# A four-layer transformer on eight cores: expert operands prepared in another order, self attentions scaling their first output half earlier

### What does this kernel compute?

```python
def _moe(x, rw, rb, w1, b1, w2, b2):           # 8 experts, hidden 1024
    router_weights = jax.nn.softmax(xf @ rw + rb, axis=-1)
    topw, topi = jax.lax.top_k(router_weights, K)
    topw = jax.nn.softmax(topw, axis=-1)
    combine = jnp.zeros((T, E), xf.dtype).at[jnp.arange(T)[:, None], topi].add(topw)
    h = jax.nn.gelu(jnp.einsum('td,edf->etf', xf, w1) + b1[:, None, :], approximate=False)
    eo = jnp.einsum('etf,efd->etd', h, w2) + b2[:, None, :]
    return jnp.einsum('etd,te->td', eo, combine)

def _attn(...):                                # self attention: causal
    a = jax.nn.softmax(scores, axis=-1)
    o = jnp.einsum('bhqk,bkhd->bqhd', a, V).reshape(Bq, Sq, Dm)
    return o @ wo + bo
```

### What was edited?

The input is split ahead of the first expert, `rtw` follows `rtp` at once, and the second group of expert 1 uses fp32 operands as expert 0 does (no `w1s` for it). In the first and fourth layers' self attentions, `fin0` goes ahead of `te2`, `tro0` ahead of `te3`, and the half projection `wh` ahead of `av3`. In the third layer's (wide) one, `tro0` also precedes `av2`, and `wh` is cut in two, one piece ahead of `av3` and one behind. The second layer's self attention is as it was.

```diff
+FIRST_SPLIT = 2
 SELF_ORDER = {
-    "plain": "... | tp2 av1 te2 fin0 rs1 |"
-             " tp3 av2 te3 tro0 | av3 |",
-    "wide": "... | tp2 av1 te2 fin0 rs1 |"
-            " tp3 av2 te3 tro0 | av3 wh |",
+    "plain": "... | tp2 av1 fin0 te2 rs1 |"
+             " tp3 av2 tro0 te3 | wh av3 |",
+    "wide": "... | tp2 av1 fin0 te2 rs1 |"
+            " tp3 tro0 av2 te3 | wh0 av3 wh1 |",
...
-    return out + ([] if L.cross or L.wide else [("wh", L)]) + last
+    return out + ([("wh", L)] if L.quant and not L.cross else []) + last
...
             if i == 1:
                 out.append(("rtp", ROUTE))
+                out.append(("rtw", ROUTE))
             if e < E - 1:
                 out.append(("ws", None, e + 1, g))
-                if g == 0:
+                if g == 0 and e + 1 >= FIRST_SPLIT:
                     out.append(("w1s", None, e + 1))
-            if i == 1:
-                out += [("rtw", ROUTE), ("hs", ROUTE)]
...
-            ("xb", ROUTE), ("ws", None, 0, 1)]
+            ("xb", ROUTE), ("ws", None, 0, 1), ("hs", ROUTE)]
...
-                        for kt in range(half * nk // 2, (half + 1) * nk // 2):
+                        tiles = range(half * nk // 2, (half + 1) * nk // 2)
+                        if a:
+                            tiles = tiles[a[0] * nk // 4:(a[0] + 1) * nk // 4]
+                        for kt in tiles:
...
-                        if g == 1 and e >= 1:
+                        if g == 1 and e >= FIRST_SPLIT:
...
                     elif kind == "hs":
+                        wait_hT(dve, L)
```

More of the change, by code:

```diff
@@ L778, in _ @@
                         half, to = int(kind == "wo"), ring_bank(key)
-                        if kind == "wh":
+                        if kind == "wh" and a != (1,):
                             wait_bank(pe, key)
@@ L799, in _ @@
                                   tile_rows[:, at:at + GM].unsqueeze(2).to_broadcast([128, GM, T]), start=True, stop=False)
-                        if g == 1 and e >= 1:
+                        if g == 1 and e >= FIRST_SPLIT:
                             pe.wait_ge(s["input_split"], 1)
-                            pe.wait_ge(s["w1_split"], e)
+                            pe.wait_ge(s["w1_split"], e - FIRST_SPLIT + 1)
                             for i in range(GM):
@@ L1360, in _ @@
                         e, = a
-                        dve.wait_ge(s["w1_high"], e)
+                        dve.wait_ge(s["w1_high"], e - FIRST_SPLIT + 1)
                         dve.tensor_tensor(w1_halves[1], expert[e][0][:, :, FF // 2:FF], w1_halves[0], ALU.subtract
```

### What did one profiled run look like?

One profiled execution on the slowest core, in us unless ns is written; L12 is line 12 of the kernel. 1 busy time (PEld: TensorE's weight loads), 2 busy tenths in 40 slices (PEclk: granted clock), 3 DMA queues, 4 the chain that ended last, 5 costly groups with the idle time before them and its releaser, 6 DMA issues.

```text
span 279.9 us, 5433 instructions; the slowest of 8 cores (275.5 to 279.9 us)
## 1 busy us (share of the span) xinstructions
PE 236.1 (84%) x1884; PEld 191.3 (68%) x1884; DVE 182.6 (65%) x463; ACT 152.2 (54%) x425; POOL 32.4 (12%) x70
## 2 busy tenths in 40 slices
PE   2998889888799999965755997999878787899886
PEld 2675568667799999743542886788766555578664
DVE  2665799657869988677668974233454755689630
ACT  2391378816477887549437992235280191278722
POOL 0003100026001000122014530100100100100010
PEclk9999999999799999996795555599999996899999
DMA  6999999976849999997000000000000000000000
GB/s 161 232 211 315 311 268 332 289 249 209 259 133 294 293 329 313 279 325 255 0 2 1 2 0 2 0 0 4 0 0 2 0 1 2 0 2 1 2 0 19
DMA packets 23034, 35.69 MB, mean 128 GB/s; under 512 B 1960, under 2 KB 19568, under 8 KB 22384
## 3 DMA queue, kind: packets, MB, share of 16 engines
q1 hardware_dynamic: 22464, 34.82, 41.5%
q10 hardware_dynamic: 544, 0.52, 0.7%
HBM read 35.23 MB, written 0.11 MB: 126 GB/s over the span
## 4 chain that ended last, share of the span: by engine, by line
PE 59%; DVE 15%; ACT 10%; issue 10%; POOL 3%; DMA 1%; SPq 0%; ACTq 0%; POOLq 0%; DVEq 0%
PE ring L646 9%; PE turned L728 8%; PE attn_out L827 7%; ACT P L941 6%; PE ring L816 5%; PE ring L784 5%; PE ring L705 4%; PE ring L807 3%; PE attn_out L791 2%; PE attn_out L764 2%; PE ring L660 2%; PE ring L653 2%; ACT P_turned L962 2%; DVE P_turned L1289 2%; DVE keys_self L1208 2%
## 5 line engine op out<-in xcount | busy, mean ns | idle before, releaser
L941 ACT ACTIVATE P<-ring,negm 112x112 f32<-112x112 f32 (+1 forms) x80 | 34.7, 448 | 22.3 <-DVE negm L1262 21.9
L728 PE MATMUL turned<-ident,P 112*125 112x112 f32 (+1 forms) x208 | 41.4, 320 | 3.7 <-DVE P_turned L1289 1.8
L728 PEld LDWEIGHTS turned<-ident,P 112*125 112x125 f32 (+1 forms) x208 | 32.3, 203 | 15.2 <-DVE P_turned L1289 6.5
L1262 DVE TENSOR_REDUCE negm<-ring 112x1 f32<-112x375 f32 (+1 forms) x44 | 24.4, 561 | 9.8 <-PE ring L713 5.8
L1289 DVE TENSOR_TENSOR P_turned<-turned,P_turned 125x336 f16<-125x336 f32 (+1 forms) x44 | 23.4, 531 | 7.1 <-ACT P_turned L962 6.4
L1046 POOL TENSOR_TENSOR nrm<-nrm,neghalf 112x1 f32<-112x1 f32 x11 | 6.8, 618 | 179.6 <-DVE nrm L1118 179.6
L962 ACT ACTIVATE P_turned<-turned 125x336 f16<-125x336 f32 (+1 forms) x44 | 20.9, 476 | 1.5 <-PE turned L728 1.4
L941 ACT ACTIVATE P<-ring,negm,dmul 112x112 f32<-112x112 f32 (+1 forms) x32 | 17.6, 563 | 7.3 <-POOL negm L1054 7.3
L705 PE MATMUL ring<-keys_context_plain,keys_self 128*112 128x375 f16 x96 | 20.1, 328 | 1.4 <-DVE keys_self L1208 1.4
L983 ACT ACTIVATE hid<-ring 128x448 f16<-128x448 f32 x16 | 8.7, 543 | 21.2 <-PE ring L816 12.7
L764 PEld LDWEIGHTS attn_out<-values_context,P_turned 125*128 125x128 f16 (+1 forms) x336 | 17.1, 103 | 2.7 <-DVE P_turned L1289 1.6
(11 more groups left out here) (197 smaller groups left out, 532.9 us busy)
## 6 DMA issues: line engine op xcount, KB each, us to landing
late_w<-in_L_xattn_e_w_dram SPq DMA_DIRECT2D x12, 1024.0 KB, 13.5
ff_w<-in_L_xattn_e_w_dram SPq DMA_DIRECT2D x2, 1024.0 KB, 14.9
attn_w<-in_L_xattn_e_w_dram SPq DMA_DIRECT2D x2, 1024.0 KB, 10.7
late_w<-in_L_xattn_wkv_dram SPq DMA_DIRECT2D x1, 2048.0 KB, 13.5
ff_w<-in_L_xattn_ff_w_dram SPq DMA_DIRECT2D x1, 2048.0 KB, 13.5
rows<-in_rows_dram SPq DMA_DIRECT2D x1, 1680.0 KB, 16.1
ff_w<-in_L_xattn_ff_w_dram SPq DMA_DIRECT2D x1, 1024.0 KB, 16.6
attn_w<-in_L_xattn_wq_dram SPq DMA_DIRECT2D x1, 1024.0 KB, 14.9
```

The source lines that it names most:

```text
L728: last = pe.transpose(TP[j % 2][0:w, i * T:(i + 1) * T], P[0:T, j % NP, i * w:(i + 1) * w], ident[0:T, 0:T])
L941: last = act.activation(P[0:T, j % NP, cs], frm[0:T, cs], ACT.Exp, bias=negm[:, j % 4, i:i + 1], scale=scale, accum_out=sums[:, parity(L), ...
L1262: dve.tensor_reduce(negm[:, j % 4, 0:L.per], src, AX.X, ALU.max, negate=True).then_inc(s["max_done"], 1)
```

### How fast was the old version?

| | |
|---|---|
| time, median of 3 runs | 284.58 us (284.02 to 284.83) |
| time of the profiled execution | 281.88 us |
| its span on the slowest core (cores: 275.5 to 279.9) | 279.9 us |
| PE busy | 236.1 us, 84% |
| DVE busy | 182.6 us, 65% |
| ACT busy | 152.2 us, 54% |
| POOL busy | 32.4 us, 12% |
| chain that ended last | PE 59%, DVE 15%, ACT 10%, issue 10% |
| POOL power of one column, L1046 | 11 times, mean 618 ns |
| stretch 58 to 76 us | PE busy 14.52 of 18.00 us, granted clock 0.91 |
| stretch 76 to 115 us | PE busy 38.58 of 39.00 us, granted clock 1.00 |

### What happened to the run time?

Change in run time: -0.79%.

Over 20 runs each, the changed kernel took 281.76 us (280.05 to 285.19) and the kernel before 284.12 us (281.31 to 287.47). The ratio is 0.9921, interval 0.9896 to 0.9945: faster by 0.8%, or 2.2 us (the medians lie 2.4 apart). The ratio leaves out the few runs in which some cores ran longer at a lower clock.

The account below looks back on a forecast made before the run. TensorE was taken to bound the kernel at the experts (38.58 us busy of 39.00 from 76 us on). 284.58 - 3.6 (experts) + 0.5 (attentions) gave about 281.5 us, range 279.8 to 283.8.

Parts of the forecast that it names:

- the mechanism at the experts: At the second expert: TensorE's 2.93 us idle for the split input goes, as its fp32 group needs no split input.
- The power on GpSimd: Ahead of the router weights: GpSimd's second power, 2.66 us beside VectorE's subtractions, should take about 0.6 after the change.
- way to a slower end: At the experts: the power takes 2.66 us by itself, nothing is won, attentions lose, 285.4 us; slower was given 0.06.
- The gain of 3.4 to 3.6 us at the experts: At the experts: 2.2 + 1.2 = 3.4 us, and some 0.2 more from the hidden group behind.
- an earlier start: At the experts: TensorE's next product starts at 70.7 instead of 72.88, counted as 2.2 us.
- a product that runs at full clock: At the experts: with no idle time for the clock to fall in, the next product takes 1.31 instead of 2.54 us.
- The wide self attention: Third layer's self attention: 0.5 us gained, its 1.95 us projection being cut around the product.
- The plain self attentions: First and fourth layers: 0.5 us lost in each, fourth product behind the half projection, its operand behind one more VectorE step.
- The net of all attentions: All self attentions together: two losses of 0.5 us and one gain of 0.5, net 0.5 us lost.
- The first layer: First layer's plain self attention: 0.5 us lost.

### Why was the prediction right, and where its sizes were off?

The forecast was 281.5 us from 284.6, a saving of 3.1; measured were 281.76 from 284.12, a saving of 2.4 by the medians and 2.2 by the ratio. Time and sign held, and so did the mechanism at the experts. That the time itself is met within 0.3 us is in part luck: the forecast started from 284.58 us, where 20 runs gave 284.12, and it saved 0.7 us too much; the two nearly cancel.

**The main cause.** The time falls because TensorE no longer waits at the second expert. Before, it idled 2.93 us there, until 71.52 us, for an input split that stood on VectorE behind two weight subtractions, a power on GpSimd and the router's weights. The change splits the input ahead of the experts, and gives that product group fp32 operands, so that no weight split is waited for either. With the change the expert stage takes 55.1 us on every core instead of 57.3, or 58.9 to 59.0 on two. With the expert part alone the kernel took 280.08 us against 283.94 (ratio 0.9818, 0.9747 to 0.9889); with the attention part alone it took 285.08 (1.0041, 1.0005 to 1.0077), so the gain is not the attentions'. Within the expert part the fp32 group is what counts: alone it brought the stage to 55.5 us, and the two moves without it only to 56.9. The 1.75 and the 0.4 us make up the 2.2, within 0.1.

**The power on GpSimd.** It was read as 0.6 us of work held up by VectorE's subtractions. Right: the same instruction took 2.66 us beside two subtractions, 1.52 beside one and 0.54 beside none, and in the first two cases it ended 0.39 us after the last subtraction. The Trainium skill, "SBUF — State Buffer", section "SBUF: two separate sides", says that VectorE and GpSimd share a pair of SBUF ports as an exclusive lock: a VectorE operation with two SBUF inputs and a GpSimd operation that reads SBUF exclude each other, and whichever starts first holds the pair for its whole instruction. By that rule the power does its work only once VectorE lets go; the 0.54 and 1.52 us agree, and the 2.66 us shows besides that it was held through both subtractions. The forecast's way to a slower end, a power that takes 2.66 us by itself, is ruled out by the 0.54. (Its 285.4 us doesn't follow from its own terms: nothing won and 0.5 lost give 285.1.)

**The gain of 3.4 to 3.6 us at the experts.** Split as forecast, into an earlier start (2.2) and a product that runs at full clock (1.2, and 0.2 for the one behind), it was true of the core that was read: core 6 went from 58.94 to 55.08, 3.9 us. In the time of the slowest core the expert part alone was worth 3.9 us by the medians too, though its interval is wide (3.2 to 7.2). As a term of every core this step was mis-sized. TensorE idled 2.93 or 2.94 us on cores 0 and 6 alike, but on core 6 the granted clock of the 6 us from 71 us on was 0.72 and on core 0 1.00:

```profile
core 0: us, PE busy (x) PEld busy (x) DVE busy (x) ACT busy (x) POOL busy (x), PEclk, DMA share, GB/s
71.00:77.00 6.00, 4.54 (x54) 4.53 (x55) 5.18 (x12) 2.87 (x4) 0.00 (x0) 1.00 0.79 240
...
core 6: us, PE busy (x) PEld busy (x) DVE busy (x) ACT busy (x) POOL busy (x), PEclk, DMA share, GB/s
71.00:77.00 6.00, 5.48 (x48) 5.38 (x49) 5.25 (x8) 2.87 (x4) 0.00 (x0) 0.72 0.96 279
```

That is the kernel before; six of its cores had the 2.2 us only to win. In the three kernels traced with the split group kept, the clock fell there on 9 of 24 cores. In the five with the fp32 group it fell on none of 40. The metric is the slowest of eight cores, so a fall that strikes two or three of them can be in it; how often it was, no run shows.

**The wide self attention.** Forecast a gain of 0.5, measured 0.35 (22.45 to 22.1 us on all cores). Right in sign.

**The plain self attentions.** Forecast a loss of 0.5 us each, as the fourth block's product would stand behind the half projection and its operand behind one more VectorE step. This is the term that was mis-sized most. The fourth layer's went from 19.0 to 20.2 us. With the plain order put back it took 19.3. The end of it in the old order (core 5 of a kernel with the self attentions of before and only the input split and the router weights moved; the stage took 18.97 us):

```profile
227.03 0.57 PE L728 MATMUL turned<-ident,P 112*112 112x112 f32 x4 [0.31 <-ACT P L944]
...
228.21 0.62 DVE L1292 TENSOR_TENSOR P_turned<-turned,P_turned 112x448 f16<-112x448 f32 x1
...
228.90 0.46 PE L764 MATMUL attn_out<-values_self,P_turned 112*128 112x16 f16 x12 [0.25 <-DVE P_turned L1292]
229.23 0.66 PE L787 MATMUL ring<-late_w,OT 128*112 128x256 f32 x2
229.46 0.29 DVE L1320 TENSOR_TENSOR hid<-attn_out,rout 112x128 f32<-112x128 f32 x1 [0.38 <-PE attn_out L764]
```

And in the new order, core 5 of the changed kernel:

```profile
225.31 0.57 PE L728 MATMUL turned<-ident,P 112*112 112x112 f32 x4 [0.32 <-ACT P L944]
...
226.96 0.33 DVE L1334 TENSOR_SCALAR OT<-ring,cols 128x112 f32<-128x112 f32 x1 [0.60 <-PE ring L772]
227.21 0.61 DVE L1292 TENSOR_TENSOR P_turned<-turned,P_turned 112x448 f16<-112x448 f32 x1
227.44 0.91 PE L787 MATMUL ring<-late_w,OT 128*112 128x256 f32 x2 [0.52 <-DVE OT L1334]
...
228.14 0.51 PE L764 MATMUL attn_out<-values_self,P_turned 112*128 112x16 f16 x12
...
228.76 0.29 DVE L1320 TENSOR_TENSOR hid<-attn_out,rout 112x128 f32<-112x128 f32 x1 [0.93 <-PE attn_out L764]
```

From the fourth block's turning to the fourth block's split it is 1.18 us before (228.21 - 227.03) and 1.90 after (227.21 - 225.31): the split, a step of VectorE, waits until the first half has gone through TensorE and back, where the forecast had counted one more VectorE step only. That is 0.72 us. The product then stands behind the projection: 1.87 us after the turning before, 2.83 after, so 0.24 more. The second half is scaled 3.45 us after the turning instead of 2.43. The measured weights are 0.72 for the split and 0.24 for the projection, and most of the 0.24 is the clock: the projection took 0.91 us here. Where it took 0.66, on core 0 of the kernel with the attention part alone, the product began 2.62 us after the turning, against 2.57 with the projection moved back behind it.

Not all of the 1.2 us is the order's. With the expert part alone, in the old order, the stage took 19.4 us on all eight cores; with the whole change and only the projection moved back it took 20.1 on all eight. In both the projection ran 1.17 or 1.18 us on all eight, so this 0.7 us is the new order's own, and it is the delay of the split. The other 0.4 us go with the lower clock: in the kernel before, the two cores whose projection ran 1.17 us took 19.4 too, and the six with 0.66 took 19.0 or 19.1. Why the clock fell there is not shown. Without the expert part the new order cost 0.9 us at the least (19.9 instead of 19.0).

The net of all attentions was forecast as 0.5 us lost. The attention part alone lost 1.2 us by its ratio (0.1 to 2.2); between the whole change (281.76) and the expert part alone (280.08), not timed side by side, lie 1.7.

**The first layer.** The forecast gave it 0.5 us as well. Here the cost is larger and less certain. Right behind its self attention the granted clock, from 24 to 34 us, was 0.66 to 0.88 on six cores of the changed kernel, and below 1.00 (0.87) on two of the kernel before. On core 1 of the changed kernel the eight products that follow the projection took 3.42 us, on core 5 1.89:

```profile
25.59 3.42 PE L667 MATMUL ring<-attn_w,cT 128*125 128x256 f32 x8
```

```profile
25.61 1.89 PE L667 MATMUL ring<-attn_w,cT 128*125 128x256 f32 x8
```

The cross attention took 32.66 and 30.97 us on these two cores. It was over 31.2 us on 20 of 24 cores in the three kernels with the new plain order and on 19 of 40 in the five with the old one. So the fall was seen more often with the new order, but the new order is no condition of it, and eight executions do not show that it is the cause. On three of the eight cores of the changed kernel the projection also waited for its weights, by 1.1 to 2.0 us, and the fourth block's product now stands behind that wait:

```profile
23.68 0.66 PE L787 MATMUL ring<-attn_w,OT 128*112 128x256 f32 x2 [1.97 <-DMA attn_w<-in_L_xattn_sa_wo_dram]
24.17 0.45 PE L764 MATMUL attn_out<-values_self,P_turned 112*128 112x16 f16 x12
```

A start of over 29 us was also seen on one core of a kernel with the old order (29.4, expert part alone), so late loads are not of the change's making; what it adds to them was not measured by itself.

### What carries over to other kernels?

A step that waits on another engine's answer should have nothing behind it in its queue that the bottleneck needs, and a cheaper form of a product is not cheaper while its operands are still being made: 0.6 us more of TensorE work bought 1.75 us here. Work pulled ahead into a wait has to be judged by what it pushes back on every engine of the chain, since a step that is ready early in program order still holds up the queue until its input is there. Where a program runs on eight cores, look at the same stretch on all of them before a clock effect is put into the sum.

### What did the runs show of the hardware?

Two VectorE subtractions in a row, each with both inputs in SBUF, kept a GpSimd operation of 0.54 us waiting through both: its record begins 0.08 us after the first (66.89 and 66.81) and ends 0.39 us after the second (69.55 and 69.16). It did not slip in between them. That the end is real shows in VectorE's next step, which waited for the result:

```profile
69.59 0.15 DVE L1421 TENSOR_SCALAR rt<-rt 112x1 f32<-112x1 f32 x1 [0.43 <-POOL rt L1062]
```

After the same wait of TensorE in the same kernel, 2.56 us on core 0 and core 5, the granted clock in the 6 us from 71 us on was 0.72 on one core and 1.00 on the other, and the 24 products behind the wait took 2.40 and 1.34 us. The price was 1.3 to 1.7 us of stage time where it fell (58.27 against 56.9 us, and 58.94 against 57.3).
